# Softmax shifts in one float16 part, and block maxima guarded inside the inverse powers

**Trace summary.** How to read it: one execution, slowest core, us unless ns; L and a number is a source line. 1 busy time by engine, 2 the same in 40 slices (tenths; PEclk the granted TensorE clock), 3 DMA queues, 4 the chain that set the end, 5 groups by cost and what they waited for, 6 DMA issues and landing times.

```text
span 1579.1 us, 34503 instructions
## 1 busy us (share of the span) xinstructions
PE 1448.4 (92%) x13858; PEld 820.0 (52%) x13858; DVE 1304.6 (83%) x2005; ACT 1035.5 (66%) x1884; POOL 432.8 (27%) x519
## 2 busy tenths in 40 slices
PE   7898888989999999999999878889999999999997
PEld 5464545354455463554453444545656555555654
DVE  6999999989679888887798999878788888978743
ACT  3244365574673866766696779885899788979431
POOL 1432141232240522331331340251322314121310
PEclk9899999899899999999999999999999999999999
DMA  6313112200201111002220004101020211101020
GB/s 227 95 55 94 48 56 68 75 15 1 75 15 42 36 41 42 22 23 55 79 76 28 1 1 151 33 13 45 2 72 15 58 41 32 41 6 45 2 82 27
DMA packets 53728, 76.34 MB, mean 48 GB/s; under 512 B 8001, under 2 KB 23361, under 8 KB 53057
## 3 DMA queue, kind: packets, MB, share of 16 engines
q1 hardware_dynamic: 53568, 74.14, 16.4%
HBM read 38.98 MB, written 9.44 MB: 31 GB/s over the span
## 4 chain that ended last, share of the span: by engine, by line
PE 48%; DVE 29%; ACT 11%; issue 7%; POOL 4%; DMA 1%; SPq 0%; ACTq 0%; POOLq 0%; DVEq 0%
PE bank L204 16%; PE bank L1205 5%; DVE mix_NM L1094 5%; DVE ssm_HS L1564 3%; PE bank L1007 2%; PE bank L540 2%; PE bank L501 2%; PE bank L1231 2%; PE bank L548 2%; PE bank L992 2%; POOL cross_P L743 2%; PE bank L563 2%; ACT mix_P L1067 1%; PE bank L490 1%; PE bank L1935 1%
## 5 line engine op out<-in xcount | busy, mean ns | idle before, releaser
L1067 ACT ACTIVATE mix_P<-bank 128x512 f32<-128x512 f32 x256 | 142.5, 605 | 51.1 <-PE bank L992 50.6
L1094 DVE TENSOR_REDUCE mix_NM<-bank 128x2 f32<-128x512 f32 x256 | 162.2, 681 | 9.6 <-PE bank L967 8.9
L743 POOL TENSOR_SCALAR_AFFINE_SELECT cross_P<-cross_P 128x256 f32<-128x256 f32 x128 | 90.4, 717 | 273.7 <-ACT cross_P L648 273.4
L1323 POOL TENSOR_TENSOR ffn_room<-ffn_room 128x512 f32<-128x512 f32 x64 | 92.5, 1447 | 246.6 <-ACT ffn_room L1262 168.0
L1564 DVE TENSOR_TENSOR_SCAN ssm_HS<-ssm_DA,ssm_DD 128x1024 f32<-128x1024 f32 x64 | 149.8, 2341 | 9.4 <-ACT ssm_DD L1515 6.0
L743 POOL TENSOR_SCALAR_AFFINE_SELECT attn_P<-attn_P 128x256 f32<-128x256 f32 x128 | 83.7, 667 | 230.3 <-ACT attn_P L648 230.0
L1935 PE MATMUL bank<-ident 128*128 128x256 bf16 x980 | 142.1, 284 | 0.4 <-DVE XR L725 0.2
L1512 ACT ACTIVATE ssm_DA<-ssm_Z,A_T 128x255 f32<-128x255 f32 x256 | 110.8, 498 | 3.2 <-DVE ssm_HS L1564 2.9
L1935 PEld LDWEIGHTS bank<-ident 128*128 128x128 bf16 x980 | 92.5, 101 | 33.4 <-issue 16.9
L648 ACT ACTIVATE attn_P<-bank 128x384 f32<-128x384 f32 x128 | 64.2, 501 | 53.3 <-PE bank L529 52.9
L648 ACT ACTIVATE cross_P<-bank 128x384 f32<-128x384 f32 x128 | 62.5, 488 | 48.0 <-PE bank L529 47.7
(11 more groups left out here) (407 smaller groups left out, 4045.1 us busy)
## 6 DMA issues: line engine op xcount, KB each, us to landing
attn_stack<-attn_P SPq DMA_DIRECT2D x96, 128.0 KB, 2.4
cross_stack<-cross_P SPq DMA_DIRECT2D x96, 128.0 KB, 2.4
ffn_room<-f_gate SPq DMA_DIRECT2D x4, 1024.0 KB, 5.4
XR<-x SPq DMA_DIRECT2D x8, 512.0 KB, 6.7
ffn_room<-f_up SPq DMA_DIRECT2D x4, 1024.0 KB, 5.4
ffn_room<-f_down SPq DMA_DIRECT2D x4, 1024.0 KB, 5.4
x_mid<-XR SPq DMA_DIRECT2D x8, 512.0 KB, 3.2
XR<-x_mid SPq DMA_DIRECT2D x8, 512.0 KB, 3.9
```

The lines of the kernel that those rows point to most:

```text
L743: nc.gpsimd.affine_select(out=diagonal, in_=diagonal, compare_op=ALU.is_ge, fill=0.0, base=0, pattern=[[0, 2], [1, P]], channel_multiplier ...
L1067: nc.scalar.activation(self.p[h % 8], bank[b4[h % 2]][:, :], ACT.Exp, scale=HD2 ** -0.5).then_inc(s["p_ready"], 1)
L1094: nc.vector.tensor_reduce(self.nm[:, t, 16 * i + 2 * g:16 * i + 2 * g + 2], bank[b4[u % 3]][:, :].rearrange("p (c k) -> p c k", c=2), AX.X ...
L1323: nc.gpsimd.tensor_tensor(self.inter[q % 2][:, 512 * (g % 2):512 * (g % 2) + 512], self.sg[g % 2], self.up[g % 2], ALU.mult).then_inc(s["i ...
```

**Starting point.**

| | before |
|---|---|
| median of 3 runs | 1574.23 us (1570.66 to 1575.67) |
| profiled execution | 1580.82 us, span of its core 1579.1 us |
| granted clock, mean | 0.964 |
| PE busy | 1448.4 us (92%) |
| VectorE (DVE) busy | 1304.6 us (83%) in 2005 instructions |
| ScalarE (ACT) busy | 1035.5 us (66%) |
| GpSimd (POOL) busy | 432.8 us (27%) |
| chain that ended last, by engine | PE 48%, DVE 29%, ACT 11%, issue 7%, POOL 4%, DMA 1% |

**Computes.**

```python
x = x + attention(layernorm(x), 16 heads of 32, causal, biases)      # layer 0, attn
x = x + grouped_attention(layernorm(x), ctx_512, 32 heads of 16)     # layer 0, mix
x = x + ffn(layernorm(x))                                            # layer 0, ffn
...
x = x + attention(layernorm(x), ctx_512, 16 heads of 32, causal)     # layer 1, cross
...
# each attention:
attn = softmax(q @ k.T * scale, axis=-1); out = attn @ v
# ffn: every operand is rounded to block floating point, blocks of 32 along the last axis
def _quantize_mx(x, ebits, mfrac, emax_elem, max_norm):
    amax = max(abs(block)); sexp = floor(log2(amax or 1)) - emax_elem
    scale = exp2(clip(sexp, -127, 127))
    return _quantize_elem(block / scale, ebits, mfrac, max_norm) * scale
# activations: 3 fraction bits, at most 7.5; weights: 1 fraction bit, at most 6
inter = silu(q_act(x) @ q_w(w_gate).T) * (q_act(x) @ q_w(w_up).T)
out = q_act(inter) @ q_w(w_down).T
```

**Patch.** The row maxima are rounded to float16 by ScalarE alone. The low part, its turn on VectorE, its transfer and its semaphore go away, and 24 letters leave VectorE's turn list (8 for each of the two attentions and the mixing); the other turn lists stay. The clamp of the block maxima to 2^-100 .. 2^120 goes away. For the weights nothing takes its place. For the intermediate the inverse powers are made from the maxima by AND and XOR, and a second pass adds and takes a maximum. The quantised weights are four times as large, which changes constants and not the number of operations.

```diff
-WEIGHT, ROWS = 0.25, 16.0
+WEIGHT, ROWS = 1.0, 16.0
...
 # Attention.pe, Mixing.pe
-                            pe.wait_ge(self.max_in, 16 * 2 * (n + 1))
+                            pe.wait_ge(self.max_in, 16 * (n + 1))
...
 # Attention.act, Mixing.act
-                nc.scalar.mul(self.nq.high[:, :], bank[self.b[2]][0:32, 0:S], 1 / RANGE).then_inc(self.nqh_ready, 1)
+                nc.scalar.mul(self.nq, bank[self.b[2]][0:32, 0:S], 1 / RANGE).then_inc(self.nq_ready, 1)
...
 # Attention.dve, Mixing.dve
-                dve.wait_ge(self.nqh_ready, n + 1)
-                nc.vector.scalar_tensor_tensor(self.nq.low[:, :], bank[self.b[2]][0:32, 0:S], 1 / RANGE,
-                                               self.nq.high[:, :], ALU.mult, ALU.subtract).then_inc(self.nq_ready, 1)
-                yield
...
 # Attention.sp, Mixing.sp
-                for i, (part, ready) in enumerate(((self.nq.high, self.nqh_ready), (self.nq.low, self.nq_ready))):
-                    sp.wait_ge(ready, n + 1)
-                    sp.dma_start(self.stack[96 + i:97 + i, 0, :, :], part[0:H1, :]).then_inc(self.max_in, 16)
+                sp.wait_ge(self.nq_ready, n + 1)
+                sp.dma_start(self.stack[96:97, 0, :, :], self.nq[0:H1, :]).then_inc(self.max_in, 16)
...
 # Quantised.dve
-                own(nc.vector.tensor_scalar(q_max, q_max, TINY, HUGE, ALU.max, ALU.min))
-                own.wait()
...
 # Hidden.dve_quantise
-                if not bounded:
-                    own(nc.vector.tensor_scalar(m, m, TINY, HUGE, ALU.max, ALU.min))
+                upper = broadcast(m.bitcast(I16)[:, 1::2], 2, 2)
+                own(nc.vector.tensor_scalar(e.bitcast(I16).rearrange("p (n r) -> p n r", r=2), upper, EXPONENT >> 16, None,
+                                            ALU.bitwise_and))
+                if bounded:
                     own.wait()
-                own(nc.vector.tensor_scalar(e.bitcast(I16).rearrange("p (n r) -> p n r", r=2),
-                                            broadcast(m.bitcast(I16)[:, 1::2], 2, 2), EXPONENT >> 16, None,
-                                            ALU.bitwise_and))
-                own.wait()
-                own(nc.vector.tensor_scalar(inv.bitcast(I16), e.bitcast(I16), -1.0, float(250 << 7), ALU.mult, ALU.add))
+                    own(nc.vector.tensor_scalar(inv.bitcast(I16), e.bitcast(I16), -1.0, float(250 << 7), ALU.mult, ALU.add))
+                else:
+                    own(nc.vector.tensor_scalar(inv.bitcast(I16).rearrange("p (n r) -> p n r", r=2), upper, EXPONENT >> 16,
+                                                EXPONENT >> 16, ALU.bitwise_and, ALU.bitwise_xor))
+                    own.wait()
+                    own(nc.vector.tensor_scalar(inv.bitcast(I16), inv.bitcast(I16), float(-5 << 7), float(1 << 7),
+                                                ALU.add, ALU.max))
                 own.wait()
```

More of the change, by code:

```diff
@@ L20 @@
 BLOCK = 32
-TINY, HUGE = 2.0 ** -100, 2.0 ** 120
 RANGE = 256.0
 ALIGN = 1.5 * 2.0 ** 23
-WEIGHT, ROWS = 0.25, 16.0
+WEIGHT, ROWS = 1.0, 16.0
 GATE = WEIGHT * ROWS
@@ L75 @@
     "dve": (
[L76 to L89, removed]
+        "daggppbbgggpgppggggggggbbbbbbbbbbbbgggggggaggggbgbbbbgggbbabbcgggdggggdggbbbbbbbbbbbbdddgddgggdd"
@@ new lines @@
+        "gddgdddgddgbdbddbbbddaddbbdddbbdggddgcgdddggddggbbbbbbbbbbbbggggggdgggggggdgbggbbdgbbddaedbbdgbb"
+        "ggdddcddgddgdddddddddddgddddddddddbddddbbbbbbbbbbbgggggggdgggggdgggbbgdbbgddbgbbddgbbcddfdddfdde"
+        "dddfdddddddfddddfdddddffdffddbdbddbfbbbbbfbffbbbffffffdfffdffafffdbffdbbbdfbfdfdfbbefddddbbddfdf"
+        "dddfddffddcddddfdfdddfddddbdddfdddbfbbbbfbbbbbbffffdffffdaffffdbfdbbbdbdfdebbcddbdbdddffddfddddd"
+        "daddfddddfddddddddddddfbbbbffbfbfbbbffdffbbbdfffdffddfeddfffddddddfdddddfdddddfddddddddbddfddbdb"
@@ new lines @@
+        "dddbbfffbbffffbbfdfcfdffdddedbbbdbbbbbbbbdbddddddddddddfdddddddddfdffddddddfdddfbfbbbbffbbfcfdhq"
+        "qffdfqqhfidiqqfdfdeddfiifddfdddddfdddddddddddddddfddfdfdddddddfffffffdffffdfffdfdffehifffjjfjjfi"
+        "jfjjffjfifjiffffjjffjffffjjjfjjkkjkjkkjrrrkirhrkrijjjikiljjjmmjjjmjjmmmjmmmmmmmmmmmmjkkkjjkkjjkj"
+        "jkjkljmjmmmmjmmnmmjjmjmmmommmmmmmmmmmmojjiiooooioiohkkkokkkjomkmmjmmkljmmjmmnjmmmomjmmmmmmmmommm"
+        "mjjjoojooojiihjjoijijjokkkkmkjkmmmkjjmkljmmjmmnjjmomjmmommmmmmmmmmmmjjjjojjjijioooookkkkkiimkmom"
@@ L90 @@
+        "mhmkjklmmjnojmmjojmmjmmommmmmmmmmmmmjojjjjjjhiioojooojjiikkkomkkkmmomkmjjkljmmnjmmjojmjmmmjmmomm"
+        "mmmmmjmmojmjjjjjjiikokkkkoiikoomokmmmjkmljmmonmmjjmmmmmmmmmmmmmmmmjjjjojjjjjjjjokkkokkkmkmmmmklo"
+        "mmnmmoomooommmommmmmmmmmmmmoooooooooommmmmommnooooooooooo"),
     "pool": (
@@ L389, in __init__ @@
                 self.s_ps, self.s_max, self.nm_ps = (for_sems(n) for n in ("s_ps", "s_max", "nm_ps"))
-                self.nqh_ready, self.nq_ready = (for_sems(n) for n in ("nqh_ready", "nq_ready"))
+                self.nq_ready = for_sems("nq_ready")
                 self.stack_in, self.max_in, self.rest_ready = (for_sems(n) for n in ("stack_in", "max_in", "rest_ready"))
@@ L399, in __init__ @@
                                 "v_ps": self.v_ps, "v_ready": self.v_ready, "s_ps": self.s_ps, "s_max": self.s_max,
-                                "nm_ps": self.nm_ps, "nqh_ready": self.nqh_ready, "nq_ready": self.nq_ready,
+                                "nm_ps": self.nm_ps, "nq_ready": self.nq_ready,
                                 "stack_in": self.stack_in, "max_in": self.max_in, "rest_ready": self.rest_ready,
@@ L809, in dve @@
                 own.wait()
-                mark = own(nc.vector.tensor_scalar(q_inv.bitcast(I16), q_e.bitcast(I16)[:, 0::2], -1.0, float(256 << 7),
+                mark = own(nc.vector.tensor_scalar(q_inv.bitcast(I16), q_e.bitcast(I16)[:, 0::2], -1.0, float(254 << 7),
                                                    ALU.mult, ALU.add))
@@ L819, in dve @@
                 own.wait(mark)
-                mark = own(nc.vector.tensor_scalar(c, c, 1.0, ALIGN / 2, ALU.max, ALU.mult))
+                mark = own(nc.vector.tensor_scalar(c, c, 0.25, ALIGN / 2, ALU.max, ALU.mult))
                 yield
@@ L835, in dve @@
                 own.wait(mark)
-                own(nc.vector.tensor_scalar(self.w16, self.w16, 6.0, -6.0, ALU.min, ALU.max))
+                own(nc.vector.tensor_scalar(self.w16, self.w16, 1.5, -1.5, ALU.min, ALU.max))
                 own.wait()
@@ L889, in __init__ @@
                 self.nm = sb(st, "mix_NM", [P, TT, 32])
-                self.nq = Split(sb(st, "mix_NQH", [32, S], F16), sb(st, "mix_NQL", [32, S], F16))
+                self.nq = sb(st, "mix_NQ", [32, 2, S], F16)[:, 0, :]
                 self.rs = sb(st, "mix_RS", [P, TT, 8])
                 names = ("cf_in", "vr_in", "cth_ready", "ct_ready", "ct_out", "k_in", "xs_zero", "xsh_ready",
-                         "xs_ready", "qs_ps", "qs_ready", "v_ready", "s_ps", "s_max", "nm_ps", "nqh_ready",
+                         "xs_ready", "qs_ps", "qs_ready", "v_ready", "s_ps", "s_max", "nm_ps",
                          "nq_ready", "max_in", "st_ps", "p_ready", "pv_done", "ot_ready", "ot_ps", "r_ready",
@@ L937, in sp @@
                 yield
-                for p, (part, ready) in enumerate(((self.nq.high, "nqh_ready"), (self.nq.low, "nq_ready"))):
-                    sp.wait_ge(s[ready], n + 1)
-                    sp.dma_start(self.q[48 + p:128:64, :, :], part[:, :]).then_inc(s["max_in"], 16)
+                sp.wait_ge(s["nq_ready"], n + 1)
+                sp.dma_start(self.q[48:128:64, :, :], self.nq).then_inc(s["max_in"], 16)
             def pe(self, pe, banks, n):
@@ L985, in pe @@
                         if v == 0:
-                            pe.wait_ge(s["max_in"], 32 * (n + 1))
+                            pe.wait_ge(s["max_in"], 16 * (n + 1))
                             pe.wait_ge(s["v_ready"], n + 1)
@@ L1058, in act @@
                 act.wait_ge(s["nm_ps"], n + 1)
-                nc.scalar.mul(self.nq.high[:, :], bank[b4[2]][0:32, 0:S], 1 / RANGE).then_inc(s["nqh_ready"], 1)
+                nc.scalar.mul(self.nq, bank[b4[2]][0:32, 0:S], 1 / RANGE).then_inc(s["nq_ready"], 1)
                 for h in range(H2 + 4):
@@ L1096, in dve @@
                                             AX.X, ALU.max, negate=True).then_inc(s["s_max"], 1)
[L1097 to L1100, removed]
                 for c in range(DC):
@@ L1768, in build @@
                 xn, split_buffer(l0, "attn_X", [P, DC, S]), sb(l0, "attn_V", [P, TT, H1, HD1]), sb(l0, "attn_NM", [P, TT, 32]),
-                split_buffer(l0, "attn_NQ", [32, S]), sb(l0, "attn_stack", [P, 2, H1, S], F16),
+                sb(l0, "attn_NQ", [32, 2, S], F16)[:, 0, :], sb(l0, "attn_stack", [P, 2, H1, S], F16),
                 sb(l0, "attn_P", [P, 8 * (S + P)]), sb(l0, "attn_RC", [P, S]), RowNorm(l0, "attn", xn)), bq, bk, bv, bo)
@@ L1821, in build @@
             cross_nm = sb(l1, "cross_NM", [P, TT, 32])
```

(2 more changed lines are left out.)

**Predicted.** No single engine was taken to bound the kernel: VectorE sets the pace early, TensorE later. Terms of 5 us before 400 us, 2 us after and 1 us from hand-overs sum to 8 us off 1574.2: 1566 us, range 1557 to 1575.

**Effect.** The kernel needs nearly the same time, 0.48% less.

The kernel takes 1566.70 us (median of 5 runs, 1565.15 to 1567.47) where the one before takes 1575.39 us (5 runs, 1570.66 to 1576.37). The ratio is 0.9952, with a 95% interval of 0.9938 to 0.9966: by this ratio 7.6 us less, 5.4 to 9.8 (the two medians differ by 8.7 us). The forecast was 1566 us.

The account below looks back on a forecast made before the run.

Parts of the forecast that it names:

- How much VectorE work is removed: Whole kernel: 9.8 us of low parts, 3.2 us of weight clamps, 3.5 us in the intermediate's quantisations, together 16.5 us.
- The weights, before 400 us: Up to 400 us: 12 weight clamps and 7 low parts, 6.0 us of VectorE work, nearly all counted, 5 us.
- The rest, after 400 us: The other 10.5 us of VectorE work: a fifth counted, 2 us, as TensorE is nearly full there.
- The hand-over of the shifts: Softmax transfers: transposed scores start about 0.6 us sooner at a third of 24 hand-overs, 5 us, of which 1 us counted.
- The way to slower: Fixed turn orders line up worse and the new inverse pass waits like the slowest clamps: 1580 us; chance of slower 0.07.

Follow-up runs that it names:

- 3.6 (inverse powers): Kernel before with only the intermediate's inverse powers made the new way, without its clamp; weight clamps and low parts stay: 1569.47 us against 1574.38, ratio 0.9977.
- softmax part: Kernel before with the 24 low parts neither made nor sent, clamps of the block maxima kept: 1570.67 us against 1571.48, ratio 0.9985.

**Why the forecast of 8 us held, and where its terms missed.**

**The main cause** is that VectorE's passes stand in the way of TensorE's fixed order. That is shown best by adding passes: each weight clamp done five times put 15.6 us on VectorE and 9.3 us on the time, each clamp of the intermediate five times 34.0 us and 20.6 us, and at equal granted clock of TensorE (by the straight line through the executions of before, further down) these are still 9.8 and 19.2 us. Where passes went away the time fell: 6.3 us (3.3 to 9.4) with the guards alone changed (the weight clamps gone and the intermediate's clamp replaced), 4.6 us (1.3 to 7.9) with the 12 weight clamps alone taken away, and 2.4 us (-0.5 to 5.3) with the 24 low parts neither made nor sent. Where only a transfer went away no gain shows: with the low parts made but not sent the ratio was 0.9996 (0.9975 to 1.0017). The parts alone add up to 2.4 + 4.6 + 3.6 (inverse powers) = 10.6 us, the whole change gave 7.6 us; their intervals of about 3 us each cover the difference. But only about half of the gain stands at equal clock: 3.3 us of the whole change, 1.5 us of the softmax part, 1.7 us of the guards and 0.6 us of the weight clamps alone, each known to 1 or 2 us. The other half came with a higher granted clock of TensorE, whose cause is open.

**How much VectorE work is removed.** The forecast was 16.5 us. The passes named did go, 9.8 us of low parts and 3.2 us of weight clamps, but VectorE's busy time fell by 12.1 us only: passes that the change leaves alone took longer, for example the 64 that multiply the scan's states 81.5 us instead of 79.6. The 3.5 us, counted for an inverse pass at 226 ns in the place of a clamp at 334 ns, are not there as such: the clamp, exponents and inverse powers of the intermediate take 25.4 us after and 28.7 us before, yet in the kernel with only that edit 27.6 us, and in the one with only the softmax part, where nothing of it is changed, 9.9 + 7.8 + 7.4 = 25.1 us. The clamp's mean of 334 ns came from a few passes that run beside GpSimd (last section), and these move from kernel to kernel.

**The weights, before 400 us.** The prediction counted 5 of 6.0 us, as VectorE sets the pace there. That is half right. The 15.6 us of added clamps had delayed the end of the weight work by 14.3 us (last copy at 368.3 us against 354.0), but the end of the kernel by 9.3 us, so a third was made up later. The 5 us counted for this stretch were too many as direct time: 0.6 of its 6.0 us is 3.6 us, an estimate that takes a removed pass to be worth as much as an added one. No run shows that. With the 12 clamps alone taken away, the last copy started only 0.8 us sooner, and at equal clock the time fell by 0.6 us.

**The rest, after 400 us.** This step failed as a rule for the stretch. The prediction took a fifth of VectorE's time there, since TensorE is 97% busy in such a stretch. The added clamps of the intermediate show 0.6, three times as much. A TensorE that is busy 97% on the average still waits at hand-overs, and the passes on the block maxima lie in one chain with the matmuls: with them five times, TensorE's wait for VectorE in front of the score products of the mixing went from 7.3 to 10.8 us, and VectorE's share of the chain that ended last from 29% to 36%. The low parts, before and after 400 us together, count for less: 2.4 us of 9.8 us, a quarter, with an interval up to a half, and 1.5 us at equal clock, which a fifth would fit. One reading, argued only, is that VectorE idled 10.0 us in front of them (2.5 + 3.1 + 4.4 us, waiting for ScalarE's high part), so that they stood where it had slack; this idle time lies before 9 of the 24.

**The hand-over of the shifts.** The prediction held that TensorE waits for the low part's transfer, issued 0.6 us behind the high part's, and counted 1 us for eight such stalls. With the low parts made but not sent the time fell by 0.6 us (3.9 less to 2.7 more), so no gain is shown. In the first hand-over of the first attention the low part's transfer was issued 3.33 us behind the high part's (68.90 against 65.57 us) and not 0.6, since VectorE had made the low part late. The stall was real and it went: the first transposed-score product starts at 68.63 us instead of 70.91 once the low part is not sent. But the weight transposes next in order start at 71.14 us instead of 71.11, held for 2.18 us by VectorE. A wait that is removed in front of another wait is not a gain.

**The granted clock,** which the prediction left out. Over 64 executions of the kernel before on three chips, the time follows the mean granted clock (executions in brackets):

| mean granted clock | before | after |
|---|---|---|
| 0.963 to 0.965 | 1579.2 us (6) | |
| 0.966 to 0.968 | 1575.6 us (18) | |
| 0.969 to 0.971 | 1572.0 us (23) | 1567.5 us (1) |
| 0.972 to 0.974 | 1570.4 us (13) | 1566.3 us (4) |
| 0.975 and more | 1568.6 us (4) | |

A straight line through the 64 gives 10.3 us for each 0.01 of clock, and they scatter about it by 1.7 us (standard deviation). The mean of before is 1573.1 us at 0.9696, that of after 1566.5 us at 0.9728. At 0.9728 the line gives 1569.8 us, so 3.3 us of the 6.6 us between these means stand at equal clock, and 3.3 us came with a higher clock. That the sum of 8 us met the measured time is therefore in part luck: 8 us were forecast from passes and waits, and at equal clock they gave 3.3 us. The three kernels without weight clamps were granted 0.9728 to 0.9734 on the average. Those with other passes taken away or rearranged had 0.9712 to 0.9719, above before's 0.9696 as well, and those with nothing taken from VectorE or with passes added 0.9675 to 0.9695. Single executions of before differ by more than all of this, 0.963 to 0.976. So the mean clock was higher where the time fell, highest without the weight clamps; that these clamps set it, apart from the rest, is not shown, nor what makes the gate grant it. Two neighbouring stages in which the two profiles differ in clock, before:

```profile
300.00:400.00 100.00, 89.56 (x908) 47.69 (x907) 89.35 (x130) 58.86 (x111) 34.38 (x34) 0.94 0.10 29
400.00:500.00 100.00, 96.89 (x929) 52.67 (x927) 74.82 (x132) 65.94 (x123) 30.79 (x38) 0.96 0.11 31
```

And after:

```profile
300.00:400.00 100.00, 89.90 (x921) 47.69 (x920) 90.00 (x129) 61.00 (x115) 34.04 (x34) 0.97 0.14 38
400.00:500.00 100.00, 96.60 (x955) 52.73 (x953) 77.55 (x136) 65.13 (x122) 30.31 (x38) 1.00 0.12 33
```

With two levels, 1.2 and 2.4 GHz, 0.94 and 0.96 before mean that 12 + 8 = 20 us of these 200 us ran at the lower; after, 6 us did, with TensorE just as busy (186.5 and 186.5 us). The Trainium skill, page "TensorE: Matmul & The Clock Gate", section "What's actually happening", says that the gate passes half or all of the pulses by how busy the array has been lately. On the two levels this case's traces agree: the granted share is 1.00 or 0.50 at every moment, about 113 us at 0.50 before (mean 0.964) and 82 us after (0.974).

**The way to slower** named in the prediction, turn orders that line up worse without the removed work, did not come: no kernel with passes removed was slower than before.

**What to carry to other kernels.**

Engines that follow fixed orders and hand work to each other have no single bound: measure what a microsecond of an engine is worth by adding passes to it in each stage, since four more copies of a small pass gave 9.3 and 20.6 us where its removal gives an effect that the runs can hardly resolve. Take the result as a sign that the passes are in the way, not as the value of a removal: 0.6 of the time reached the end when it was added, and for the removed weight clamps no such share could be shown. Don't take 97% busy of one engine as proof that the other's time is free. Before counting a removed wait, look at what the next instruction in that engine's order waits for, and for effects below half a per cent note the granted clock of each execution beside its time.

**What the runs showed of the hardware that was not expected.**

A short pass of VectorE is sometimes held until GpSimd's pass ends. Before, at 630 us (timeline):

```profile
630.11 1.27 POOL L1323 TENSOR_TENSOR ffn_room<-ffn_room 128x512 f32<-128x512 f32 x1 [0.74 <-ACT ffn_room L1262]
630.31 1.10 DVE L1154 TENSOR_SCALAR ffn_m<-ffn_m 128x32 f32<-128x32 f32 x1
631.45 0.20 DVE L1156 TENSOR_SCALAR ffn_e<-ffn_m 128x64 int16<-128x64 int16 x1
```

After, at the same place of the work:

```profile
622.79 1.27 POOL L1314 TENSOR_TENSOR ffn_room<-ffn_room 128x512 f32<-128x512 f32 x1 [0.74 <-ACT ffn_room L1253]
622.99 1.11 DVE L1141 TENSOR_SCALAR ffn_e<-ffn_m 128x64 int16<-128x64 int16 x1
624.02 0.18 DVE L1147 TENSOR_SCALAR ffn_inv<-ffn_m 128x64 int16<-128x64 int16 x1
```

The clamp of 128 x 32 values, whose median is 0.18 us, takes 1.10 us and ends at 631.41 us, when GpSimd's pass ends (631.38). With the clamp gone the delay has not gone: the exponents, 0.20 us otherwise, take 1.11 us in its place. That is why the mean of 334 ns promised more than the removal gave; the median would not have. In the trace before, 27 of the 320 passes of this kind (TENSOR_SCALAR, in groups of 12 and more) took over 1.5 times their group's median, and GpSimd was at work during all 27; it was also at work beside 49 that were not slow. What sets them apart is who began: at 26 of the 27 GpSimd's instruction had begun first (at the other, 15 ns later), while at 19 of the 49 VectorE had, and at 29 of the other 30 GpSimd had at most 0.24 us left. The Trainium skill, page "SBUF — State Buffer", section "SBUF: two separate sides", says that VectorE and GpSimd share one pair of ports, that a VectorE pass in a mode with two ports needs it, and that whichever starts first holds it for its whole instruction. The slow passes agree, and so do 48 of the 49 others, though no run here shows that these passes run in such a mode; one pass of 0.69 us ran undisturbed though GpSimd had 0.73 us left.

The same kernel spreads over 14 us (1567.48 to 1581.38 us in 35 executions on one chip), most of it with its granted clock (0.976 and 0.963 at the two ends), so that one profile against another says little: with the low parts made but not sent the profiled span was 1567.2 us, 11.9 us below that of before, and the median was the same.
